# Reordering the start and the end of a vision tower's first stage, and the start of its expert stage

### What is the reference?

```python
h = concat([cls, patches(x) @ W.T + b]) + pos_embed          # 64 x 37 x 256
h = h + attention(layernorm(h), Wq, bq, Wk, bk, Wv, bv, Wo, bo)   # 16 heads, one K and V
xf = layernorm(h)                                            # 2368 rows
scores = softmax(xf @ gate_w.T)
vals, idx = top_k(scores.T, 296)                             # per expert: 296 rows
y = layernorm(xf[idx]) * ln_w + ln_b
out = (gelu(y @ fc1.T + b1) @ fc2.T + b2) * vals
h = h + xf.at[idx].add(out)
```

### Which lines change?

1. At launch: the positions (`pos`) are loaded ahead of the weights and counted with the class token's loads, the two key and value biases (`early_in`) after them. ACT and DVE split the patches of group 0 first and `w_q`, `w_kv` behind them; the wait for `early_in` comes after that.
2. The constants of the second stage are made by POOL in the first stage's launch (`ChoiceReady.make`), in buffers that live through both stages.
3. In the last step of the first stage DVE computes the gate's weights ahead of the second norm, and then `ym` and `yo` itself, in place of POOL.
4. In the second stage the comparison `hot_tiles(1)` (DVE) waits until POOL has issued the gathers of expert 0 (`gather_out`), the transposes of expert 0's rows go ahead of `find_tokens(1)` on PE, and `tokens_out(1)` comes after `rows_out(0)` on DVE.

```diff
             images(0, 0)
             load(base_in, (base[:, :], row(tok_b)))
+            load(cls_in, *((pos[i * S:(i + 1) * S, :], pos_embed[0]) for i in range(IPT)))
             load(w_q_here, (w_q_in, slices(Wq)))
             load(w_kv_here, *((w_kv_in[:, n, :, e, :], slices(w)) for n, w in enumerate((Wk, Wv)) for e in range(2)))
-            load(early_in, *((pos[i * S:(i + 1) * S, :], pos_embed[0]) for i in range(IPT)),
-                 *((b[e * DK:(e + 1) * DK, :], column(v)) for b, v in ((b_k2, bk), (b_v2, bv)) for e in range(2)))
             sp.wait_ge(base_in, 16)
             load(cls_in, *((base[i * S:i * S + 1, :], cls_token[0]) for i in range(IPT)))
+            load(early_in, *((b[e * DK:(e + 1) * DK, :], column(v)) for b, v in ((b_k2, bk), (b_v2, bv)) for e in range(2)))
...
                 if front and not attend:
                     for j in range(3):
                         patch_out(f, j)
+                    for parts, whole, here, loads in ((w_q, w_q_in, w_q_here, 1), (w_kv, w_kv_in, w_kv_here, 4)):
+                        act.wait_ge(here, 16 * loads)
+                        nc.scalar.activation(parts[0].ap(), whole, ACT.Copy).then_inc(w_in_high, 1)
+                    act.wait_ge(early_in, 16 * 4)
...
             sort_pixels(act, lambda o, i: nc.scalar.activation(o, i, ACT.Copy), 0, 0, 0, 0)
-            for parts, whole, here, loads in ((w_q, w_q_in, w_q_here, 1), (w_kv, w_kv_in, w_kv_here, 4)):
-                act.wait_ge(here, 16 * loads)
-                nc.scalar.activation(parts[0].ap(), whole, ACT.Copy).then_inc(w_in_high, 1)
-            act.wait_ge(early_in, 16 * (IPT + 4))
             steps(act, step)
...
-            pool.wait_ge(early_in, 16 * (IPT + 4))
-            pool.wait_ge(cls_in, 16 * IPT)
+            choice.make(pool)
+            pool.wait_ge(cls_in, 16 * 2 * IPT)
             nc.gpsimd.tensor_tensor(table[:, :], base[:, :], pos[:, :], ALU.add).then_inc(table_made, 1)
-            pool.wait_ge(late_in, 16 * 3)
...
                 if front and not attend:
                     for j in range(3):
                         patch_low(f, j)
+                    for n, (parts, whole) in enumerate(((w_q, w_q_in), (w_kv, w_kv_in))):
+                        dve.wait_ge(w_in_high, n + 1)
+                        nc.vector.tensor_tensor(parts[1].ap(), whole, parts[0].ap(), ALU.subtract).then_inc(w_in_low, 1)
+                    dve.wait_ge(early_in, 16 * 4)
...
+                elif tail:
+                    gate_weights()
+                    dve.wait_ge(ym_made, t)
+                    normalise(yn, xn1, mv2, rstd2, ln2_rstd, yn_made, t)
+                    dve.wait_ge(yn_made, 2 * (t + 1))
+                    nc.vector.tensor_tensor(ym[:, :, :], yn[:, :, :], both(lnw[:, :]), ALU.mult).then_inc(ym_made, 1)
+                    dve.wait_ge(ym_made, t + 1)
+                    dve.wait_ge(late_in, 16 * 3)
+                    nc.vector.tensor_tensor(yo[:, :, 0:D], ym[:, :, :], both(lnb[:, :]), ALU.add).then_inc(y_made, 1)
...
             gather(0, 0)
+            nc.gpsimd.memset(note[:, :], 0.0).then_inc(gather_out, 1)
...
             pe.wait_ge(marks_made, 1)
-            for e in range(2):
-                find_tokens(e)
+            find_tokens(0)
...
             row_transposes(0, 0, 0)
+            find_tokens(1)
...
-            dve.wait_ge(made, 2)
+            dve.wait_ge(choice.made, 4)
...
-            for e in range(2):
-                hot_tiles(e, 0, NT)
-                tokens_out(e, e)
+            hot_tiles(0, 0, NT)
+            tokens_out(0, 0)
+            dve.wait_ge(gather_out, 1)
+            hot_tiles(1, 0, NT)
...
             rows_out(0, 0)
+            tokens_out(1, 1)
```

More of the change, by code:

```diff
@@ L60, in program @@
         route = Route(nc, ctx)
+        choice = ChoiceReady(nc, ctx)
         with ExitStack() as stage:
-            embed_and_attend(nc, stage, const, route, x, tok_W, tok_b, cls_token, pos_embed, Wq, bq, Wk, bk, Wv, bv,
+            embed_and_attend(nc, stage, const, route, choice, x, tok_W, tok_b, cls_token, pos_embed, Wq, bq, Wk, bk, Wv, bv,
                              Wo, bo, gate_w, ln_w, ln_b, acc_rows, y_rows, sent_rows, scores)
@@ L68, in program @@
             ready.scratch(stage)
-            expert_choice(nc, stage, const, ready, route, scores, fc1s, b1s, fc2s, b2s, acc_rows, y_rows)
+            expert_choice(nc, stage, const, ready, route, choice, scores, fc1s, b1s, fc2s, b2s, acc_rows, y_rows)
         end_stage(nc, const)
@@ L98, in constants, with embed_and_attend @@
     return c
-def embed_and_attend(nc, ctx, const, route, x, tok_W, tok_b, cls_token, pos_embed, Wq, bq, Wk, bk, Wv, bv,
+def embed_and_attend(nc, ctx, const, route, choice, x, tok_W, tok_b, cls_token, pos_embed, Wq, bq, Wk, bk, Wv, bv,
                      Wo, bo, gate_w, ln_w, ln_b, acc_rows, y_rows, sent_rows, scores):
@@ L694, in step @@
                     pool.wait_ge(emb_out, f + 1)
+                    if not attend:
+                        pool.wait_ge(late_in, 16 * 3)
                     nc.gpsimd.tensor_tensor(h0b[fp][:, :, :], h0[:, :, :], both(b_o[:, :]),
                                             ALU.add).then_inc(h0b_made, 1)
-                if tail:
+                if tail and (attend or front):
                     pool.wait_ge(yn_made, 2 * (t + 1))
@@ L853, in step, with gate_weights @@
                                                 every(vmask[:, :], b1 - b0), ALU.mult).then_inc(vt_out, 1)
-                if tail:
-                    dve.wait_ge(ym_made, t)
-                    normalise(yn, xn1, mv2, rstd2, ln2_rstd, yn_made, t)
+                def gate_weights():
                     dve.wait_ge(lg_exp, t + 1)
@@ L881, in _, with expert_choice @@
                 sort_pixels(dve, nc.vector.tensor_copy, j, 0, 0, 0)
[L882 to L885, removed]
             steps(dve, step)
-def expert_choice(nc, ctx, const, ready, route, scores, fc1s, b1s, fc2s, b2s, acc_rows, y_rows):
+def expert_choice(nc, ctx, const, ready, route, choice, scores, fc1s, b1s, fc2s, b2s, acc_rows, y_rows):
     sb = lambda n, s, d=F32: ctx.enter_context(nc.sbuf_tensor(n, s, d))
@@ L902, in expert_choice @@
     F = NF * P
-    NST = -(-CAP // P)
-    LAST = CAP - (NST - 1) * P
-    rows_in = [P] * (NST - 1) + [LAST]
     FAR = 4095.0
@@ L908, in expert_choice @@
     ROUNDS = HIGH_ROUNDS + LOW_ROUNDS
-    NCAND = 3
-    LPE = NT // 2
-    LANES = NE * LPE
+    NCAND, LPE, LANES, NST = choice.NCAND, choice.LPE, choice.LANES, choice.NST
+    valid, ones_b, tri, iota_s, iota_j = choice.valid, choice.ones_b, choice.tri, choice.iota_s, choice.iota_j
+    tile_no, row_no, step_no, same, ones_l, lone = (choice.tile_no, choice.row_no, choice.step_no, choice.same,
+                                                    choice.ones_l, choice.lone)
+    LAST = CAP - (NST - 1) * P
+    rows_in = [P] * (NST - 1) + [LAST]
     UNIT = 2.0 ** -16
     weight_of = lambda i: float(4 ** (HIGH_ROUNDS - 1 - i)) if i < HIGH_ROUNDS else UNIT * 4 ** (ROUNDS - 1 - i)
-    valid = sb("valid", [R, NT])
     valid1 = sb("valid1", [R, NT])
@@ L924, in expert_choice @@
     cnt = sb("cnt", [LANES, NCAND], BF16)
-    step_no = sb("step_no", [LANES, NCAND])
     cand = [sb(f"cand{i}", [LANES, NCAND]) for i in range(2)]
@@ L928, in expert_choice @@
     digit = sb("digit", [LANES, 1])
[L929 to L933, removed]
     spoken = sb("spoken", [LANES, NE, 2])
@@ L936, in expert_choice @@
     cur = sb("cur", [R, NE])
-    ones_b = sb("ones_b", [R, P], BF16)
-    tri = sb("tri", [R, R], BF16)
     sel = sb("sel", [R, 2, NE, NT], BF16)
@@ L951, in expert_choice @@
     lo = sb("lo", [R, NE, NT], BF16)
[L952 to L955, removed]
     in_tile = sb("in_tile", [R, NE * NT, NST], F32)
@@ L959, in expert_choice @@
     tile_rows = sb("tile_rows", [P, NST])
+    note = sb("note", [1, 1])
     to_gather = [sb(f"to_gather{i}", [P, NST], I32) for i in range(2)]
@@ L986, in expert_choice @@
     sofar = pY[0][0:LANES, NCAND:NCAND + 2]
-    made, link = sem("made"), sem("link")
+    link = sem("link")
     sc_masked, turned, counted, summed, digit_made, cand_made, spoken_made, told_done = (
@@ L991, in expert_choice @@
                          "spoken_made", "told_done"))
-    routed = sem("routed")
+    routed, gather_out = sem("routed"), sem("gather_out")
     prefix_done, marks_made, hot_made, ids_done, tile_rows_made, to_gather_made, to_scatter_made = (
@@ L1054, in _ @@
         def _(pool):
[L1055 to L1084, removed]
             def gather(e, par):
@@ L1160, in _ @@
             mm.then_inc(turned, 1)
-            pe.wait_ge(made, 4)
+            pe.wait_ge(choice.made, 4)
             pe.wait_ge(b_here, 32)
@@ L1631, in make, with __init__ @@
                        allow_small_or_imprecise_dtypes=True).then_inc(self.made, 1)
+class ChoiceReady:
+    NCAND = 3
+    LPE = NT // 2
+    LANES = NE * LPE
+    NST = -(-CAP // P)
+    def __init__(self, nc, ctx):
```

(44 more changed lines are left out.)

### What does the profiler show before the change?

The page is one execution under the profiler, slowest core; times in us unless marked ns, Lnnn a source line. Parts: engine busy times, 40 slices in busy tenths (PEclk is TensorE's granted clock), DMA queues, the critical chain, the costliest instruction groups (busy, mean ns, idle before and its releaser), DMA issues. The chain is left out here.

```text
span 1003.6 us, 18694 instructions
## 1 busy us (share of the span) xinstructions
PE 803.1 (80%) x5612; PEld 718.6 (72%) x5612; DVE 632.5 (63%) x1809; ACT 395.5 (39%) x971; POOL 433.2 (43%) x436
## 2 busy tenths in 40 slices
PE   2789999999999997414499999936799997399990
PEld 1778988889888986402499999926678874299990
DVE  2387777877777666468576556412589988645440
ACT  3233343333333332003265555614654432056660
POOL 1021343332333233384773333343357776526763
PEclk9889999999889888655599899967989999699995
DMA  5200347754570000172135452139001111256751
GB/s 171 84 5 23 107 116 184 188 147 132 123 187 18 20 10 10 28 238 85 26 103 131 122 159 43 18 59 237 13 21 55 56 48 50 82 130 120 109 56 14
DMA packets 75003, 88.60 MB, mean 88 GB/s; under 512 B 7862, under 2 KB 69214, under 8 KB 74928
## 3 DMA queue, kind: packets, MB, share of 16 engines
q1 hardware_dynamic: 62512, 72.87, 26.4%
q0 software_dynamic: 12416, 14.81, 9.0%
HBM read 45.06 MB, written 43.71 MB: 88 GB/s over the span
## 5 line engine op out<-in xcount | busy, mean ns | idle before, releaser
L675 POOL TENSOR_TENSOR shared<-shared,sinv 111x444 f32<-111x444 f32 x33 | 30.8, 933 | 163.8 <-DVE sinv L761 163.8
L2267 POOL DMA_INDIRECT out_dram<-r_h,r_x x44 | 68.2, 1549 | 58.6 <-ACT r_h L2174 32.2
L1110 POOL DMA_INDIRECT acc_rows<-ow,to_scatter x24 | 39.3, 1636 | 62.4 <-DVE ow L1477 57.5
L401 PE MATMUL a_o<-PT,Vbd 74*128 74x296 f32 x132 | 52.0, 480 | 11.7 <-DVE OT_low L771 11.7
L1307 ACT ACTIVATE h_whole<-c_h,bT 128x296 f32<-128x296 f32 x64 | 32.5, 508 | 65.0 <-PE c_h L2537 65.0
L769 DVE CAST OT_high<-a_o 128x296 fp32r<-128x296 f32 x66 | 30.4, 461 | 32.8 <-PE a_o L401 32.7
L2196 POOL DMA_INDIRECT sent_rows<-r_x,r_slot x44 | 45.8, 1040 | 11.5 <-issue 11.1
L1090 POOL DMA_INDIRECT yg<-y_rows,to_gather x24 | 26.5, 1104 | 44.6 <-DVE to_gather L1451 26.9
L553 ACT ACTIVATE shared<-shared 111x444 f32<-111x444 f32 x33 | 19.0, 575 | 66.1 <-DVE shared L750 66.1
L1147 PE MATMUL c_w<-ident,fc_rows 128*128 128x128 f32 x256 | 44.2, 302 | 0.0
L573 ACT ACTIVATE PT<-a_pt 74x296 f32<-74x296 f32 x66 | 27.1, 410 | 41.1 <-PE a_pt L394 40.8
(11 more groups left out here) (385 smaller groups left out, 2705.5 us busy)
## 6 DMA issues: line engine op xcount, KB each, us to landing
sent_rows<-blank SPq DMA_DIRECT2D x12, 1855.0 KB, 12.7
fc_rows<-in_L_ffn_fc1s_dram SPq DMA_DIRECT2D x8, 1024.0 KB, 5.5
fc_rows<-in_L_ffn_fc2s_dram SPq DMA_DIRECT2D x8, 1024.0 KB, 7.6
x_in<-in_x_dram SPq DMA_DIRECT2D x10, 648.0 KB
r_x<-sent_rows SPq DMA_DIRECT2D x44, 132.5 KB, 2.3
y_rows<-shared SPq DMA_DIRECT2D x11, 198.0 KB, 2.1
acc_rows<-shared SPq DMA_DIRECT2D x11, 192.0 KB, 2.1
out_dram<-r_h SPq DMA_DIRECT2D x10, 192.0 KB
```

What stands on the lines that cost most here:

```text
L401: nc.tensor.matmul(pO[:, 0:NPAIR * S], Vbd[par][:, b, :], PT[b % 2][:, :], start=True, stop=True).then_inc(o_done, 1)
L675: nc.gpsimd.tensor_tensor(v, v, spread(sinv[:, j, :], S), ALU.mult).then_inc(s_prob, 1)
L1110: nc.gpsimd.indirect_dma_start(out=acc_rows[:, :], out_offset=bass.IndirectOffsetOnAxis(ap=to_scatter[par][0:n, j:j + 1], axis=0), in_=ow[ ...
L2267: nc.gpsimd.indirect_dma_start(out=out_rows[:, :], out_offset=bass.IndirectOffsetOnAxis(ap=xg[n % NIN][:, D:D + 1].bitcast(I32), axis=0), ...
```

### How fast was the old version?

| what | before |
|---|---|
| time, median of 3 | 1002.84 us |
| the profiled execution's own time | 1005.65 us |
| its span | 1003.6 us |
| mean granted PE clock | 0.88 |
| busy: PE, DVE, POOL, ACT | 80%, 63%, 43%, 39% |
| first instruction of the second stage (POOL) | 431.64 us |
| first matmul of the loop over experts | 492.57 us |

### What did the forecast say?

PE was taken to wait only in the first 32 us and between the stages, and to be nine tenths busy or more in between. 8.0 + 1.2 + 1.8 + 1.2 = 12.2 us, from 1002.8 to about 990.6; forecast 991, range 985 to 997.

### What happened to the run time?

The kernel now needs 0.67% less time.

| | before | changed |
|---|---|---|
| time, median of 15 runs | 1003.72 us | 996.03 us |
| lowest to highest | 995.23 to 1010.41 | 988.52 to 998.12 |
| ratio, 95% interval | | 0.9933 (0.9907 to 0.9960) |
| the profiled execution's own time, its span | 1005.65, 1003.6 us | 996.29, 994.6 us |
| mean granted PE clock of that execution | 0.88 | 0.88 |

The kernel is faster by 0.67% (0.40 to 0.93%): 6.7 us by the ratio, 7.7 us between the medians, 9.0 us between the two profiled spans.

The account below looks back on a forecast made before the run.

Parts of the forecast that it names:

- faster by over 1%: Whole kernel: the outcome given the highest chance, 0.63, beside a forecast of 991 us.
- within 1%: Whole kernel: the outcome of a time within 1% of the kernel before, chance 0.34.
- the scatter of the runs: Whole kernel: more likely only part of the gain is lost, as the runs before differ by 7 us among themselves.
- The launch: At launch: patches split first, ACT begins at about 14.3 instead of 22.55, the sum comes at about 23.4: 8.0 us.
- What starts earlier should stay earlier.: Between launch and the turn of the stages: PE is nine tenths busy or more, so an earlier start should last.
- The rival, that a busier PE is granted less of its clock: Both stages: PE gets less clock (0.88 before) and POOL's later gathers delay the second expert: 1004 us; slower 0.03.
- The end of the first stage, 1.2 us: End of the first stage: POOL's two passes of 1.26 us go to DVE, at 0.69 a pass: 1.2 us.
- The constants, 1.8 us: Start of the second stage: DVE, held by POOL's constants from 431.64 to 433.54, no longer waits: 1.8 us.
- The first gather, 1.2 us: First gather: POOL's 3.09 us falls to 0.97 without the DVE comparison, saving 2.1 us, of which 1.2 us remain.
- The later gather of expert 1 has some 8 us of slack.: Second stage: expert 1's gather can come later, with some 8 us of slack; no cost in the sum.
- POOL's later gathers hold up the second expert: Second stage: part of the strongest way to the other side, with PE's lower clock: 1004 us; slower 0.03.

### Why the prediction came out as it did

The main cause of the gain is the launch: the embedding of the first images and their norm no longer wait for things they don't need. Two waits had to go together, that of ACT and DVE for the weights and biases ahead of splitting the patches, and that of POOL for the loads of `late_in`. With the patches split ahead of `w_q` and `w_kv` alone, the embedded rows were there at 23.5 us in place of 31.6, but POOL's first reciprocal root, which the norm of these rows needs, stood behind a wait for the load of `ln_b`, which landed at 32.3 us, and the normed and transposed rows came only 1.25 us sooner. With that wait also moved behind the norm they came 8.9 us sooner (28.66 in place of 37.56). In the changed kernel they came at 28.99; with that one wait put back they were at 36.44 again, and with the weights split first again at 37.55. The loads' new order, the constants and the last norm are not needed for this: with the loads in their old order the embedded rows were there at 23.54, with the new one at 23.88.

The times agree with this without measuring it. The kernel with only these two waits moved took 990.4 us against 1004.4 beside it (ratio 0.987, 0.979 to 0.995, four runs), but only 8.9 of the 15.0 us between the profiled spans are the launch's; another 6.9 us came within the first stage, whose clock was granted higher in that execution (0.93 and 1.00 over 250:275 and 275:300, 0.86 in both in the kernel before).

The range held, close to its end: 991 us forecast, 985 to 997, and 996.0 measured. Forecast was a gain of 12.2 us; it is 6.7 by the ratio, or 0.67%, so that "faster by over 1%", which had a chance of 0.63, did not come true, and "within 1%" (0.34) did. The range was wide enough for a part of the gain to be lost, but the prediction put that down to the scatter of the runs and named no place for the loss; that the forecast still covers the result is in part luck. Point by point:

- **The launch, 8.0 us forecast.** The traces show 7.8 us at the sum with the table and 8.6 once the rows are normed and transposed. The size is right, its reason was half of it: the prediction put it down to the splits' order and followed the path only as far as the sum. It never asked what POOL waits for behind it. Before the change the wait for `ln_b` was hidden, since the sum came only at 31.64 and POOL's root at 33.65.
- **"What starts earlier should stay earlier."** True of the first stage: 8.6 us of lead at its start and 8.5 at its last addition, 375 us later, in two executions with much the same clock. The rival, that a busier PE is granted less of its clock, is not seen either: 0.88 in both profiled executions.
- **The end of the first stage, 1.2 us** (two passes of the last norm on DVE in place of POOL): the lead grew from 8.5 to 9.8 at the last store. **The constants, 1.8 us** (POOL makes them at launch, so that DVE doesn't wait for them at the start of the second stage): it grew to 11.7. Both sums were taken from the right rows (those of the second give 1.9).
- **The first gather, 1.2 us**: 1.6 by the trace (57.4 us from `masked`, DVE's first instruction of the second stage, to the first expert matmul in place of 59.0; 59.0 again with part 4 of the change, the later comparison and gathers of expert 1, undone). POOL's first indirect DMA took 1.23 us alone (not the 0.97 of the later ones, which the prediction used) and 3.08 to 3.09 in the four kernels with the DVE comparison beside it.
- **"The later gather of expert 1 has some 8 us of slack."** This is the step that failed: the later gather was put at no cost. It held for expert 1, whose rows were transposed without a wait, and stopped there. Behind that gather POOL makes the second head's powers, one instruction of 18.5 us, and behind that stands the gather of expert 2. Moving expert 1's gather behind the first expert's rows put the powers from 0.6 us ahead of the first expert matmul to 4.8 us behind it, and PE waited 2.2 us for expert 2. With the powers cut in two and the second half put behind that gather the wait was gone, and the time from the first expert matmul to the end fell from 515.3 to 511.9 us; with the whole of part 4 undone it was 511.5 (before: 511.0). So part 4 won 1.6 us and cost 3.8. The prediction had named "POOL's later gathers hold up the second expert" among the ways to a loss, without a price and only for a time of 1004 us; it was the third expert that they held up.

Of these 3.8 us the trace gives 2.2 to the wait and 0.3 to the steps before the transposes of expert 2. The rest, 1.3 us behind these transposes, came back in both experiments that took the wait away, all but 0.3 us of it, but no row names it, and in the three kernels that have the wait it varies from 0.6 to 1.4 us; it stays open.

The other 0.5 us of the 4.3 lost behind the first expert matmul are not part 4's, as they stay with it undone. They fall in the first expert step: PE works at half its full rate there (granted clock 0.50), and full clock came 4.6 us after the first expert matmul in the kernel before, 6.0 in the changed one, 5.7 with part 4 undone, and 5.8 in the kernel before with only the two waits of the launch moved. What sets that moment isn't shown.

Where the rest of the forecast went: the lead was 13.3 us at the first expert matmul and 9.0 at the end of the profiled spans, and the gain is 6.7 (4.0 to 9.3) by the ratio. The last step needs no cause, as 9.0 lies within the interval.

### What carries over to other kernels?

When a wait is taken away, follow the released work engine by engine to the next thing that PE needs, and look at every wait that stands ahead of it in program order, also those that cost nothing today: a wait for a batch of loads at the head of an engine's stream can hide behind the one you remove. Wait for a load where its value is used.

When a short instruction is moved on an engine that has a long one in its queue, the price is paid by whatever stands behind the long one. The slack to look at is that of the instruction after it.

Two parts of 8 us and of 1 us in one change should be tried apart: here the small one, the later comparison and gathers of expert 1, took back more than it gave.

### What did the runs show of the hardware?

**PE's clock differs between executions with the same work.** In the changed kernel with the weights split ahead of the patches again the first stage begins like that of the kernel before (`xnT_high`, the first normed rows transposed, at 37.55 and 37.56), and yet its last addition to `h1` came at 406.09 in place of 412.57. Busy time by engine, PE's granted clock, DMA share and GB/s of 275 to 300 us, the kernel before:

```profile
core 0: us, PE busy (x) PEld busy (x) DVE busy (x) ACT busy (x) POOL busy (x), PEclk, DMA share, GB/s
275.00:300.00 25.00, 23.62 (x176) 21.82 (x175) 20.16 (x58) 8.46 (x25) 7.75 (x10) 0.86 0.72 188
```

and the changed kernel with the weights split first again:

```profile
275.00:300.00 25.00, 23.53 (x199) 21.55 (x198) 20.37 (x58) 10.68 (x30) 9.95 (x13) 1.00 0.69 188
```

PE is as busy in both, but gets 199 products done in place of 176: the clock was granted at 0.86 of full speed (a mixture of the levels 1.2 and 2.4 GHz) and at 1.00. DMA traffic was alike. By the products done, the work of these 25 us takes 22.1 us at 1.00, by the clock 21.5: an estimate of 2.9 to 3.5 of the 6.5 us from this stretch alone (in the 25 us before it the clock was 0.86 and 0.93). The times of the kernel before go the same way: of its 32 runs beside the experiments the twelve with 1008 us or more had a mean clock of 0.866 to 0.876, the nine under 1000 us one of 0.878 to 0.890. So parts of 1 to 2 us are read from traces here. What decides the clock isn't shown by these runs.

**A DVE comparison held POOL's indirect DMA back.** In the kernel before, the first gather, issued at 482.34, took 3.09 us beside a DVE TENSOR_TENSOR of two bfloat16 inputs from SBUF (481.23 to 484.31), that is until 1.1 us after its end; alone it took 1.23 us. All four kernels in which the comparison ran beside the first gather show 3.08 or 3.09 us, the four others 1.23. The Trainium skill, page "SBUF — State Buffer", section "Who interferes with whom", says that a `tensor_tensor` with both inputs in SBUF contends with GpSimd's reads, takes only the read side of the port pair that DVE and GpSimd share, and so, as an inference, does not hold up the writing of descriptors. Here it did hold up an indirect DMA. As that DMA also reads its row numbers (`to_gather`) from SBUF, either the inference is wrong or it is this read that waited; no run here tells them apart. The 1.1 us left behind the comparison's end, nearly the 1.23 us of the gather alone, look as if it had waited for the whole comparison.

**DVE slowed beside POOL.** DVE's norm of the first group, two instructions of 111x256, took 1.59 or 1.60 us in the four kernels where POOL's addition of `bo` ran beside it, and 0.73 or 0.74 us in the four others, the changed kernel among them, where POOL was still waiting for its load. That is the 0.8 us by which the launch's lead grew between the sum with the table (7.8 us) and the transposed rows (8.6 us).
